# Attention operands of two heads in the two partition halves, scores and maximum parts alternating

## The edit

The operand tiles hold two heads side by side on the partitions: even heads in partitions 0 to 52, odd heads in 64 to 116, with half the columns. Both sets have tiles of their own (one lay over other tiles before). Maximum parts contract 52 rows (96 before), scores 53 (97 before). Before each score, TensorE issues one part of a maximum block of a head in the other half: in steps 0 to 7 one of a block's two parts, in steps 8 to 11 a whole block; the mask that ends the block is issued after the score. The heads are taken in the order 0, 2, 1, 3. Each operand load and each load of the maximum row is two transfers. The zero fills of the query operands are gone.

```diff
-KM = 96
+KP = P // 2
...
+        qop = [by_chunk(att_part(f"qop{i}", [P, QC * QH // 2 * 512], F16)) for i in range(2)]
+        kop = [by_chunk(att_part(f"kop{i}", [P, QC * QH // 2 * 512], F16)) for i in range(2)]
...
-            sp.dma_start(op[par][0:KR, q, :, :], src[:, par * QH:(par + 1) * QH, :]).then_inc(done, 16)
+            for w in range(2):
+                heads = src[:, par * QH:(par + 1) * QH, :].rearrange("r (j w) n -> r w j n", w=2)
+                sp.dma_start(op[par][KP * w:KP * w + KR, q, :, :], heads[:, w, :, :]).then_inc(done, 16)
...
+        ORDER = (0, 2, 1, 3)
         def block_of(v):
-            return v % HEAVY // GT, GT * (QC - 1 - v // HEAVY) + v % GT
+            if v < HEAVY:
+                w, i = 1 - v % 2, v // 2
+            else:
+                w, i = 1 - v % 4 // 2, (v - HEAVY) // 4 * 2 + v % 2
+            return 2 * (i // GT) + w, GT * (QC - 1 - v // HEAVY) + i % GT
...
+        def half_of(j, n):
+            return slice(KP * (j % 2), KP * (j % 2) + n)
+
+        def pe_max_part(pe, u, par, v, q):
+            j, qt = block_of(v)
+            w = min(512, (qt + 1) * P - q * 512)
+            if q == 0:
+                pe.wait_ge(mx_done, MU * u + v + 1)
+            nc.tensor.matmul(mid[:, 2 * (v % 2) + q, 0:w],
+                             qop[par][half_of(j, KR), qt // GT, j // 2, (qt % GT) * P:(qt % GT + 1) * P],
+                             kop[par][half_of(j, KR), q, j // 2, 0:w], start=True, stop=False, skip_group_check=True)
+
+        def pe_max_mask(pe, v):
+            qt = block_of(v)[1]
+            nc.tensor.matmul(mid[:, 2 * (v % 2) + qt // 4, (qt % 4) * P:(qt % 4 + 1) * P], ident[:], masks[:, 0, :],
+                             start=False, stop=True, skip_group_check=True).then_inc(s_ready, 1)
...
-        def pe_scores(pe, u, par, s, j):
+        def pe_scores(pe, u, par, s, i):
...
-            e = QH * s + j
+            e, j = QH * s + i, ORDER[i]
...
+            rows_ = half_of(j, KR + 1)
             last = nc.tensor.matmul(bank[e % 2][:, c0:512],
-                                    kop[par][0:KM + 1, kt // GT, j, (kt % GT) * P:(kt % GT + 1) * P],
-                                    qop[par][0:KM + 1, qc, j, c0:512], start=True, stop=not diag,
+                                    kop[par][rows_, kt // GT, j // 2, (kt % GT) * P:(kt % GT + 1) * P],
+                                    qop[par][rows_, qc, j // 2, c0:512], start=True, stop=not diag,
...
-                for j in range(QH):
-                    pe_scores(pe, u, par, s, j)
-                    for v in M_SLOTS.get(QH * s + j, ()) if nxt else ():
-                        if v == 0:
-                            pe.wait_ge(op_in[1 - par], 48 * (i + par + 1))
+                for i in range(QH):
+                    e = QH * s + i
+                    v, q = (e // 2, e % 2) if e < 2 * HEAVY else (e - HEAVY, 0)
+                    if nxt:
+                        if e == 0:
+                            pe.wait_ge(op_in[1 - par], 96 * (step + par + 1))
                         if v == HEAVY:
-                            pe.wait_ge(ql_in[1 - par], 16 * (i + par + 1))
-                        pe_max_block(pe, u + 1, 1 - par, v)
+                            pe.wait_ge(ql_in[1 - par], 32 * (step + par + 1))
+                        pe_max_part(pe, u + 1, 1 - par, v, q)
+                    pe_scores(pe, u, par, s, i)
+                    if nxt and (q or v >= HEAVY):
+                        pe_max_mask(pe, v)
...
-            nc.vector.memset(qop[1], 0.0).then_inc(fill_done, 1)
```

More of the change, by code:

```diff
@@ L235, in by_chunk @@
         def by_chunk(v):
-            return v.rearrange("p (q j c) -> p q j c", q=QC, j=QH)
-        qop = [by_chunk(att_part("qop", [P, QC * QH * 512], F16)), by_chunk(xTh[:].rearrange("p k c -> p (k c)"))]
-        kop = [by_chunk(att_part("kop", [P, QC * QH * 512], F16)), by_chunk(xTl[:].rearrange("p k c -> p (k c)"))]
+            return v.rearrange("p (q j c) -> p q j c", q=QC, j=QH // 2)
+        qop = [by_chunk(att_part(f"qop{i}", [P, QC * QH // 2 * 512], F16)) for i in range(2)]
+        kop = [by_chunk(att_part(f"kop{i}", [P, QC * QH // 2 * 512], F16)) for i in range(2)]
         vals = att_part("vals", [P, B * 2 * TT * HH * VW], F32)
@@ L1165, in block_kernel @@
         HEAVY = MU // QC
[L1166 to L1170, removed]
+        M_OUT = 2 * QH + HEAVY
         HALF = 4 * QC
@@ L1188, in pe_qkv_blocks @@
                 if v == 0:
-                    pe.wait_ge(op_in[0], 48)
+                    pe.wait_ge(op_in[0], 96)
                 if v == HEAVY:
-                    pe.wait_ge(ql_in[0], 16)
+                    pe.wait_ge(ql_in[0], 32)
                 pe_max_block(pe, 0, 0, v)
@@ L1291, in sp_load_lower @@
             sp_load(sp, i, par, 0, 0, ql_in[par])
+        ORDER = (0, 2, 1, 3)
         def block_of(v):
-            return v % HEAVY // GT, GT * (QC - 1 - v // HEAVY) + v % GT
-        def pe_max_block(pe, u, par, v):
[L1299 to L1308, removed]
+            if v < HEAVY:
[3 more added lines that the diff above has]
+            return 2 * (i // GT) + w, GT * (QC - 1 - v // HEAVY) + i % GT
@@ new lines, in place_of @@
+        def place_of(v):
+            j, qt = block_of(v)
+            return v // HEAVY * HEAVY + j % 2 * (HEAVY // 2) + j // 2 * GT + qt % GT
+        def half_of(j, n):
+            return slice(KP * (j % 2), KP * (j % 2) + n)
+        def pe_max_part(pe, u, par, v, q):
+            j, qt = block_of(v)
+            w = min(512, (qt + 1) * P - q * 512)
[4 more added lines that the diff above has]
+                             kop[par][half_of(j, KR), q, j // 2, 0:w], start=True, stop=False, skip_group_check=True)
@@ L1310, in dve_max_block @@
+        def pe_max_mask(pe, v):
+            qt = block_of(v)[1]
+            nc.tensor.matmul(mid[:, 2 * (v % 2) + qt // 4, (qt % 4) * P:(qt % 4 + 1) * P], ident[:], masks[:, 0, :],
+                             start=False, stop=True, skip_group_check=True).then_inc(s_ready, 1)
+        def pe_max_block(pe, u, par, v):
+            for q in range(block_of(v)[1] // GT + 1):
+                pe_max_part(pe, u, par, v, q)
+            pe_max_mask(pe, v)
         def dve_max_block(dve, u, v):
-            qt = block_of(v)[1]
+            qt, at = block_of(v)[1], place_of(v)
@@ L1312, in dve_max_block @@
             dve.wait_ge(s_ready, MU * u + v + 1)
             flat = mid[:, 2 * (v % 2):2 * (v % 2) + 2, :].rearrange("p a b -> p (a b)")
-            nc.vector.tensor_reduce(mxs[:, v:v + 1], flat[:, 0:(qt + 1) * P], AX.X, ALU.max).then_inc(mx_done, 1)
+            nc.vector.tensor_reduce(mxs[:, at:at + 1], flat[:, 0:(qt + 1) * P], AX.X, ALU.max).then_inc(mx_done, 1)
         def dve_max_end(dve, u, h):
@@ L1338, in sp_max_row @@
             sp.wait_ge(mT_done, 2 * u + h + 1)
-            sp.dma_start(qop[par][KM:KM + 1, QC - 1 - h, :, :].rearrange("p j c -> p (j c)"),
-                         mT[:, par, h, :]).then_inc(m_in[par][h], 16)
-        def pe_scores(pe, u, par, s, j):
+            for w in range(2):
+                row = KP * w + KR
+                sp.dma_start(qop[par][row:row + 1, QC - 1 - h, :, :].rearrange("p j c -> p (j c)"),
+                             mT[w * (HEAVY // 2):(w + 1) * (HEAVY // 2), par, h, :]).then_inc(m_in[par][h], 16)
+        def pe_scores(pe, u, par, s, i):
             qc, kt = STEPS[s]
             c0 = span(s)
-            e = QH * s + j
+            e, j = QH * s + i, ORDER[i]
             pe.wait_ge(exp_done, QH * NS * u + e + 1)
             diag = kt >= 4 * qc
+            rows_ = half_of(j, KR + 1)
             last = nc.tensor.matmul(bank[e % 2][:, c0:512],
-                                    kop[par][0:KM + 1, kt // GT, j, (kt % GT) * P:(kt % GT + 1) * P],
-                                    qop[par][0:KM + 1, qc, j, c0:512], start=True, stop=not diag,
+                                    kop[par][rows_, kt // GT, j // 2, (kt % GT) * P:(kt % GT + 1) * P],
+                                    qop[par][rows_, qc, j // 2, c0:512], start=True, stop=not diag,
                                     skip_group_check=True)
@@ L1360, in act_exp @@
             act.wait_ge(pv_done, NS * u + s + 1)
-            for j in range(QH):
-                e = QH * s + j
+            for i, j in enumerate(ORDER):
+                e = QH * s + i
                 act.wait_ge(st_ready, QH * NS * u + e + 1)
@@ L1397, in dve_out, with pe_unit @@
                                     ALU.mult).then_inc(att_done, 1)
-        def pe_unit(pe, u, par, i, nxt=True, steps={}):
-            pe.wait_ge(m_in[par][0], 16 * (i + 1))
+        def pe_unit(pe, u, par, step, nxt=True, steps={}):
+            pe.wait_ge(m_in[par][0], 32 * (step + 1))
             for s in range(NS):
                 if s == HALF:
-                    pe.wait_ge(m_in[par][1], 16 * (i + 1))
-                for j in range(QH):
-                    pe_scores(pe, u, par, s, j)
```

(27 more changed lines are left out.)

## What the kernel has to compute

```python
scores = jnp.einsum('bhqd,bhkd->bhqk', q, k) / math.sqrt(D)
causal = jnp.triu(jnp.ones((S, S), dtype=bool), k=1)
scores = jnp.where(causal[None, None], -jnp.inf, scores)
scores = scores + _alibi_bias(S)[None]
probs = jax.nn.softmax(scores, axis=-1)
out = jnp.einsum('bhqk,bhkd->bhqd', probs, v)
```

## Baseline

| what | value |
|---|---|
| median of three | 1084.91 us |
| profiled execution | 1084.34 us |
| its span | 1082.3 us |
| TensorE busy, whole span | 894.5 us (83%) |
| VectorE busy | 691.2 us (64%) |
| ScalarE busy | 519.0 us (48%) |
| maximum reductions, VectorE, 256 | 188.5 us |
| exponentials, ScalarE, 384 | 173.0 us |
| maximum parts, TensorE, 384 | 377 ns median each |
| scores, TensorE, 384 | 331 and 338 ns mean each |
| granted TensorE clock, 566 to 850 us | 1.00 |

### One profiled run, no edit

How to read it: one execution, slowest core, us unless ns; L and a number is a source line. 1 busy time by engine, 2 the same in 40 slices (tenths; PEclk the granted TensorE clock), 3 DMA queues, 4 the chain that set the end, 5 groups by cost and what they waited for, 6 DMA issues and landing times.

```text
span 1082.3 us, 20070 instructions
## 1 busy us (share of the span) xinstructions
PE 894.5 (83%) x6656; PEld 522.9 (48%) x6656; DVE 691.2 (64%) x1573; ACT 519.0 (48%) x987; POOL 182.9 (17%) x173
## 2 busy tenths in 40 slices
PE   3976454997888999868769999999988678899996
PEld 1654232554556776444324334443433445577753
DVE  5577979555764444885757777777762758544456
ACT  5772213454434554225136766666665435255431
POOL 1011101003540002632010000000000036200074
PEclk8998666798999999979889999999999779899998
DMA  8425910000122442314221101100100012233343
GB/s 297 137 82 235 404 40 0 1 2 33 57 73 74 128 126 78 91 39 138 87 73 27 24 17 32 32 16 16 32 2 1 1 40 74 79 122 122 100 118 122
DMA packets 55914, 85.78 MB, mean 79 GB/s; under 512 B 7704, under 2 KB 44696, under 8 KB 55832
## 3 DMA queue, kind: packets, MB, share of 16 engines
q1 hardware_dynamic: 47296, 65.87, 18.8%
q0 software_dynamic: 6144, 16.79, 5.0%
q10 hardware_dynamic: 2400, 2.14, 0.6%
HBM read 39.88 MB, written 45.35 MB: 79 GB/s over the span
## 4 chain that ended last, share of the span: by engine, by line
PE 45%; issue 28%; DVE 11%; ACT 5%; POOL 5%; DMA 4%; SPq 1%; POOLq 0%; DVEq 0%; ACTq 0%
PE mid L599 7%; PE bank L1349 7%; PE ybank L1372 6%; PE mid L1305 5%; PE ybank L621 5%; PE mid L545 4%; ACT shared L1364 3%; POOL shared L1137 3%; PE bank L589 3%; PE ybank L562 2%; PE mid L610 2%; DVE x L1015 2%; POOL scratch_tokens L1129 1%; DMA shared<-scratch_operands 1%; DMA xTl<-scratch_operands 1%
## 5 line engine op out<-in xcount | busy, mean ns | idle before, releaser
L1314 DVE TENSOR_REDUCE mxs<-mid 128x1 f32<-128x768 f32 (+7 forms) x256 | 188.5, 756 | 73.1 <-PE mid L1307 69.2
L1364 ACT ACTIVATE shared<-bank 128x512 f32<-128x512 f32 (+3 forms) x384 | 173.0, 489 | 93.4 <-PE bank L1354 62.5
L1137 POOL DMA_INDIRECT shared<-scratch_outputs,shared x64 | 64.1, 1002 | 220.2 <-issue 122.9
L562 PE MATMUL ybank<-wh,shared 128*128 128x256 f16 (+1 forms) x384 | 72.2, 276 | 20.3 <-DVE shared L975 14.3
L1027 DVE SCALAR_TENSOR_TENSOR shared<-mid,shared 128x176 f32<-128x176 f32 x78 | 26.7, 342 | 93.7 <-ACT shared L767 93.7
L599 PE MATMUL mid<-wh,shared 128*128 x312 | 85.5, 322 | 0.0
L1120 POOL TENSOR_TENSOR rstd<-ve,mhalf 128x4 f32<-128x4 f32 x24 | 31.7, 1319 | 294.6 <-DVE ve L812 294.5
L1372 PE MATMUL ybank<-shared,hT 128*17 128x512 f32 (+3 forms) x768 | 79.3, 491 | 0.0
L750 ACT ACTIVATE shared<-mid 128x512 f32<-128x512 f32 (+1 forms) x48 | 28.5, 595 | 101.8 <-PE mid L545 101.8
L1129 POOL DMA_INDIRECT scratch_tokens<-stage,shared x64 | 65.2, 1018 | 52.1 <-DVE shared L904 34.6
L763 ACT COPY shared<-bank 128x512 f16<-128x512 f16 x78 | 45.6, 585 | 58.0 <-PE bank L589 57.8
(11 more groups left out here) (262 smaller groups left out, 2016.1 us busy)
## 6 DMA issues: line engine op xcount, KB each, us to landing
scratch_tokens<-stage SPq DMA_DIRECT2D x34, 512.0 KB, 5.2
stage<-in_w SPq DMA_DIRECT2D x20, 532.0 KB, 3.7
hT<-scratch_tokens SPq DMA_DIRECT2D x78, 128.0 KB, 2.1
scratch_outputs<-hT SPq DMA_DIRECT2D x78, 128.0 KB, 2.0
scratch_operands<-shared SPq DMA_DIRECT2D x48, 128.0 KB, 1.8
shared<-scratch_operands SPq DMA_DIRECT2D x16, 208.0 KB
x<-in_x ACTq DMA_DIRECT2D x4, 512.0 KB, 12.1
out_x<-x SPq DMA_DIRECT2D x4, 512.0 KB, 3.3
```

Source lines behind the costliest of these rows:

```text
L562: last = nc.tensor.matmul(ybank[:, t // 2, (t % 2) * D:(t % 2 + 1) * D], us[r_, q % 3, t * P:(t + 1) * P], ws[r_, O_SP + c * D:O_SP + (c + ...
L1137: nc.gpsimd.indirect_dma_start(got[:, g % 2, t, j, :], None, y_dram, bass.IndirectOffsetOnAxis(ap=gidx[:, j, g * GT + t:g * GT + t + 1], a ...
L1314: nc.vector.tensor_reduce(mxs[:, v:v + 1], flat[:, 0:(qt + 1) * P], AX.X, ALU.max).then_inc(mx_done, 1)
L1364: nc.scalar.activation(prob_t[:, s % 2, j, c0:512], bank[e % 2][:, c0:512], ACT.Exp, scale=1 / SS).then_inc(exp_done, 1)
```

## Timing with the edit

Slower: a run takes 4.6% more time than it did.

The kernel after takes 1132.91 us (median of 4, 1130.61 to 1134.76), the kernel before 1083.07 us beside it: a ratio of 1.0462, 95% interval 1.0426 to 1.0497. It is slower by 50 us, where 14 were forecast (1099 us, from 1084.91) and 1118 us was the upper bound.

A forecast was written before the change was run, and what follows sets the result against it. TensorE was taken to set attention's pace, busy 32.8 of 35 us per unit. Seven units times (0.8 net switches over overlap + 1.2 head start) gave 14 us more: 1099 us, between 1081 and 1118.

The forecast's parts named there:

- head start: At a unit's start, the first two scores no longer run before the operand load lands: 1.2 us lost, seven times.
- overlap against changes of the row count: Per attention unit, 5.8 us of TensorE work hidden against 6.1 us of added switches: net +0.3 to +1 us.
- 2.4 columns per ns: TensorE's rate assumed for maximum parts and scores: 18432 columns of each per unit, 7.7 us each.
- The overlap: Maximum part and score in opposite partition halves run together, each part hiding its score or hidden: about 5.8 us less per unit.
- each change between 64-row and 128-row matmuls: Masks contracting 128 rows between 64-row matmuls: about 0.09 us a switch, 6.1 us per unit.
- the bunched heavy blocks: Two maximum blocks of 1024 columns fall in the last short steps of a unit; named without a size.
- The strongest way to the other side: Switches fall into existing waits and overlap is real, giving back 2 us per unit and more: 1075 us; faster had chance 0.22.

## Afterwards

### Why the prediction was wrong

The prediction said slower, by 14 us, with 1081 to 1118 as its range; the kernel became slower by 50 us, a ratio of 1.0462 (1.0426 to 1.0497).

**The main cause is in two parts.** First, the new order: each maximum part, with its wait for VectorE or for the operand load, stands ahead of a score in TensorE's program. With this order alone, in the old layout, the kernel took 1110.30 us, about 28 of the 50. When the operand wait and the parts of steps 8 to 11 were put behind the scores again in that kernel, it took 1091.80 us, so 18.5 us belong to those two placements. Second, the layout in halves, the other 23 us, beside which TensorE's clock falls. The granted clock was 0.58 in 8 us at a unit's start and 0.50 for 16 us near the start of the last unit, where it had been 1.00.

The prediction's 14 us were 8 for the first (1.2 us of head start in each of seven units) and 6 for the second (0.8 us in each of seven units, for overlap against changes of the row count). Both terms were too small.

**The step that failed: a full clock was taken for granted.** The sum put the same 2.4 columns per ns on 52-row and 53-row matmuls as on 96 and 97 rows. Contracting 52 and 53 rows in the kernel before, with nothing else changed, took 1340.55 us: TensorE busy for 29.20 of 30 us at a clock of 0.50. With 65 and 66 rows it was 1113.26 us, with the clock at 0.50 for some stretches, and the kernel before, with 96 and 97, kept 1.00 from 566 to 850 us, even where TensorE was idle for 2.15 of 8 us.

The sum also counted the layout only in the seven units where parts and scores stand together, and put nothing on the places where a half has no partner. Most of its loss is there: 8.6 and 10.6 us of the 27 between the profiled runs of the kernel after and of the order alone. The stretch before the first unit, with maximum parts and no scores, took 50.2 us (mean clock 0.74), against 41.6 with the order alone in the old layout (0.90). The last unit has scores alone, in the same sequence in both kernels:

| stretch of the last unit | order alone: us (clock) | kernel after: us (clock) | difference |
|---|---|---|---|
| start to step 4 | 18.87 (0.82) | 23.69 (0.57) | +4.8 |
| steps 4 to 7 | 13.84 (1.00) | 15.05 (1.00) | +1.2 |
| step 8 to the end | 9.67 (1.00) | 14.26 (0.61) | +4.6 |

Where the clock is full in both, the layout costs 1.2 us in steps with 16 masks; 9.4 of the 10.6 us are in the stretches where the clock is lower. No run isolates the clock's share of all 23 us. Nor are the contracted rows the only thing that goes with it: with the order alone and 96 and 97 rows the clock fell too, to 0.50 for 6 us in the last unit, so a part of the order's 28 us is clock as well. Why it fell there stays open.

**The overlap was real, and so was its price.** The claim was that two halves run at once and that each change between 64-row and 128-row matmuls costs about 0.09 us. Both held: part and score start in the same hundredth of a microsecond, two such pairs of 512 columns 0.23 us apart, and a change costs 0.10. But the sum for a unit was off on both sides. It let every part hide its score (5.8 us), while eight of 48 scores in one unit started 0.14 to 0.48 us after their part, the latest four (0.38 to 0.48 us) because they waited for ScalarE to free their bank. And it counted some 68 changes (6.1 us); in program order there are about 80, eight in each diagonal step and four in each full one, which is 7.2 us at its own price. In steps 2 to 6 of a unit, nearly all at full clock, the two came out about even: 15.27 us against 15.11 before, and 14.86 with the order alone. The forecast was a loss of 0.3 to 1 us for a whole unit.

**The head start was sized right, but it isn't a term by itself.** The prediction gave 1.2 us per unit for the first two scores that now wait for the load. The traces show 1.2 us (1.89 to 3.11 from the last copy of a unit to the next one's first exponential). Putting those scores back ahead of the wait in the kernel after returned all of it at that place (1.90), and the whole kernel took 1130.24 us, 2.7 less, within the intervals of the two runs: the clock fell to 0.50 at a unit's start all the same.

**VectorE's waits were seen and not priced.** The prediction named the bunched heavy blocks and put nothing on them, and passed over the waits of steps 8 to 11. Step 7 to the end of the unit lost 2.4 us per unit, and 1.8 us with the order alone. In that kernel the maximum part waits for VectorE (0.55 us at one place, 0.15 and 0.26 at two others) and holds back a score for which ScalarE is already idle. With the parts of steps 8 to 11 behind the scores again, 0.9 us of the loss stayed; that goes with the new sequence of block sizes or the parts of step 7, which no run tells apart.

**The strongest way to the other side** (changes of row count that fall into idle time, and 1075 us) needed idle time on TensorE. In steps 2 to 6 before there was almost none: it was busy for 14.80 of 15 us there, and a kernel whose overlap and changes come out even, as above, fits that.

### What to carry to other kernels

On an engine that works in program order, keep work with a wait of its own behind the instruction that the slowest chain needs, not ahead of it, even if the two could run together: with two such placements put back, 18.5 of 28 us returned here. When matmuls are narrowed to half the rows, read the granted clock before any sum of columns, above all where a half has no partner: an engine that was busy for 29.20 of 30 us was still given half its clock. Masks or other full-height matmuls between half-height ones cost a change on either side (0.10 us each here), and the overlap has to win that back first; count these changes in program order.

### What the runs showed of the hardware

With nothing but the contracted rows changed, from 96 and 97 to 65 and 66 to 52 and 53, the kernel took 1082 to 1083, 1113.26 and 1340.55 us. The arithmetic is the same: the rows left out were zero on the query side. At 53 rows a TensorE busy for 29.20 of 30 us was held at its lower level of 1.2 GHz. The Trainium skill, TensorE: Matmul & The Clock Gate, What's actually happening, says that the clock is set by how busy the engine has been. That does not cover it: with 97 rows, 5.85 of 8 us busy kept 2.4 GHz. The rows don't cover it alone either: in the last unit of the kernel with the new order and 96 and 97 rows the clock was at 0.50 for 6 us, with TensorE busy for 5.72 of them.

With less TensorE work the clock was lower too. With the masks left out of the kernel after, a unit of 41 us had a clock of 0.67, against 0.90 in a window of 35 us with them, and the kernel gained only 3.7 us of 1132.91. What set the level is not settled by these runs.

Two matmuls in opposite partition halves, writing different banks, started at the same recorded time (614.12), and the next such pair 0.23 us later: 512 columns of both took what 512 columns of one take. The Trainium skill, TensorE: Matmul & The Clock Gate, The mechanism, describes such overlap of row tiles, and the trace agrees.
